# The attention-to-FFN seam of a fused cross-attention + ternary FFN kernel: residual add of the last two token tiles moved to TensorE, output scales moved to GpSimd, and a new instruction order

### What is the reference?

```
x = x + attn(layernorm(x), ctx_512, Wq, Wkv, Wout)      # 16 heads of 16, causal; only the first 56 context rows count
y = layernorm(x)
gate = silu(qlinear(y, w_gate)); up = qlinear(y, w_up)  # I = 1024
x = x + qlinear(gate * up, w_down)

def qlinear(x, w):
    ws = mean(abs(w)) + 1e-5; wq = clip(round(w / ws), -1, 1)
    xs = max(abs(x), axis=-1) / 127 + 1e-5; xq = clip(round(x / xs), -128, 127)
    return (xq @ wq.T) * xs * ws
```

### What does the change do?

1. **The last two tiles' residual.** For t = 5 and 6 (SUM_TILES) TensorE adds x: an identity product with x_sb opens the accumulation in the op's bank. bn_stats reads the bank, and ScalarE copies the bank into x_sb behind both silus of that slot. GpSimd's normalisation waits for that copy. VectorE's add for these tiles is gone.
2. **Scales.** Both s_out products go from VectorE to GpSimd: the one for gate and up behind the token rounding, the one for down behind the rounding of h.
3. **The seam.** op of tile 5 goes from slot 8 to slot 9. In slots 3, 5 and 8 aT stands behind tr on TensorE and behind the exponentials on ScalarE. XQ_SLOTS puts the xqT of tiles 0 and 1 one slot later, of tile 2 two slots later and of tile 3 one slot later.
4. **The end.** In slot 16 the down projection of tile 5 stands ahead of the transposes of tile 6. VectorE rounds both halves of tile 6. FINISHER gives tile 2 to VectorE and tile 3 stays with ScalarE and GpSimd.
5. **The beginning and the attention.** One warming product less; the second half of wkvT later; in slot 0 xT of tile 1 ahead of k. ScalarE takes xT 0, wqT and the sum of magnitudes of w_up (2.28 us of VectorE in slot 3 before), VectorE takes the reads of kT, xT 5, woT, xT 6 and two q. The k widening on GpSimd moves to slots 0 and 2. The rounding signs on ScalarE move: three of them stand in slot 6.

```diff
-OP_SLOTS = [3, 4, 5, 6, 7, 8, 10]
+OP_SLOTS = [3, 4, 5, 6, 7, 9, 10]
 AMAX_SLOTS = [4, 5, 6, 7, 8, 10, 11]
-XQ_SLOTS = [5, 6, 7, 9, 11, 12, 13]
+XQ_SLOTS = [6, 7, 9, 10, 11, 12, 13]
-ABS_SLOTS = {(0, 'scalar'): [0], (3, 'scalar'): [2], (3, 'vector'): [1]}
-MEAN_SLOTS = [1, 4, 4]
+ABS_SLOTS = {(0, 'scalar'): [0], (1, 'scalar'): [1], (3, 'scalar'): [2]}
+MEAN_SLOTS = [1, 3, 4]
-SIGN_SLOTS = [3, 4, 5, 5, 6, 6]
-WARM_MORE = {('ctxT', 0): 1, ('wkvT', 1): 3}
+SIGN_SLOTS = [4, 5, 5, 6, 6, 6]
+WARM_MORE = {('wkvT', 0): 3}
+SUM_TILES = [5, 6]
+AT_BEHIND = [3, 5, 8]
-SUB_BEHIND = {0: 3, 1: 4, 2: 4, 3: 4}
+SUB_BEHIND = {0: 4, 1: 1, 2: 9, 3: 3}
-WIDENINGS = {0: [], 1: [(1, 1, 1)], 2: [(1, 1, 0)], 3: [(1, 0, 1), (1, 0, 0)]}
+WIDENINGS = {0: [(1, 1, 0)], 1: [], 2: [(1, 1, 1), (1, 0, 1), (1, 0, 0)], 3: []}
- ('gpsimd', 'gpsimd'), ('vector', 'gpsimd')]
-FINISHER = ['gpsimd', 'gpsimd', 'gpsimd', 'gpsimd', 'vector', 'vector', 'vector']
+ ('gpsimd', 'gpsimd'), ('vector', 'vector')]
+FINISHER = ['gpsimd', 'gpsimd', 'vector', 'gpsimd', 'vector', 'vector', 'vector']
...
+                    if t in SUM_TILES:
+                        wait_read(pool, ("op", t))
                     normalise(NT + t, t, y_sb[:, t % 2, :], yn_ready)
+            def gate_up_scales(s):
+                if s in AMAX_AT:
+                    t = AMAX_AT[s]
+                    pool.wait_ge(y_scale_ready, t + 1)
+                    wait_read(pool, ("mean", 0), ("mean", 1))
+                    nc.gpsimd.tensor_tensor(s_out[:, 0:2, t], w_scale[:, 0:2], s_tok[:, 0, t:t + 1].to_broadcast([P, 2]),
+                                            ALU.mult).then_inc(gu_scale_ready, 1)
+            def down_scales(s):
+                t = s - GU0
+                if 0 <= t < NT:
+                    pool.wait_ge(h_scale_ready, t + 1)
+                    wait_read(pool, ("mean", 2))
+                    nc.gpsimd.tensor_tensor(s_out[:, 2, t:t + 1], s_tok[:, 1, t:t + 1], w_scale[:, 2:3],
+                                            ALU.mult).then_inc(dn_scale_ready, 1)
...
+            def read_sum(s):
+                if s in OP_AT and OP_AT[s] in SUM_TILES:
+                    t = OP_AT[s]
+                    n = misc_no[("op", t)]
+                    act.wait_ge(stats_ready, NT + t + 1)
+                    copy(x_sb[:, t, :], MI[n % NB][:, 0:C]).then_inc(misc_read[n % NB], 1)
...
             def second_stats(s):
                 if s in OP_AT:
                     t = OP_AT[s]
+                    if t in SUM_TILES:
+                        n = misc_no[("op", t)]
+                        dve.wait_ge(misc_written, n + 1)
+                        nc.vector.bn_stats(stats[:, NT + t, :], MI[n % NB][:, 0:C]).then_inc(stats_ready, 1)
...
+                    whole = t in SUM_TILES
+                    if whole:
+                        mm(bank[:, 0:C], ident[:, :], x_sb[:, t, :], start=True, stop=False)
                     for a in range(HALVES):
                         last = mm(bank[:, 0:C], attnT[:, a, P * t:P * t + P], woT[:, a, :],
-                                  start=(a == 0), stop=(a == HALVES - 1))
+                                  start=(a == 0 and not whole), stop=(a == HALVES - 1))
...
-                transpose_gated(s)
-                down_projection(s)
+                if s == HT0 + NT - 1:
+                    down_projection(s)
+                    transpose_gated(s)
+                else:
+                    transpose_gated(s)
+                    down_projection(s)
```

More of the change, by code:

```diff
@@ L138, in xattn_ffn @@
         at_last = [("aT", NP - 1)] if s == NP else []
-        for job in at_jobs + tr_jobs + misc[s] + op_jobs + pv_jobs + at_last + ht_jobs + dn_jobs:
+        first_jobs = tr_jobs + at_jobs if s in AT_BEHIND else at_jobs + tr_jobs
+        last_jobs = dn_jobs + ht_jobs if s == HT0 + NT - 1 else ht_jobs + dn_jobs
+        for job in first_jobs + misc[s] + op_jobs + pv_jobs + at_last + last_jobs:
             misc_no[job] = len(misc_no)
@@ L553, in _ @@
                 round_gated(s, 1)
+                down_scales(s)
                 add_residual(s)
@@ L638, in _ @@
             for s in range(NT_SLOT0, SLOTS):
-                if s == NT_SLOT0:
+                if s == NT_SLOT0 and s not in AT_BEHIND:
                     read_attention(s - 2)
                 exponentials(s)
+                if s == NT_SLOT0 and s in AT_BEHIND:
+                    read_attention(s - 2)
                 read_misc_banks(s, 0, None)
@@ L646, in _ @@
                 silu_gate(s, 1)
+                read_sum(s)
                 read_gated(s)
@@ L747, in add_attention @@
             def add_attention(s):
-                if s in OP_AT:
+                if s in OP_AT and OP_AT[s] not in SUM_TILES:
                     t = OP_AT[s]
@@ L1129, in _ @@
                 scores(s)
-                transpose_attention(s - 2)
+                if s not in AT_BEHIND:
+                    transpose_attention(s - 2)
                 transpose_scores(s)
+                if s in AT_BEHIND:
+                    transpose_attention(s - 2)
                 misc_products(s)
```

34 lines of the change are left out of this document (15 added, 19 removed).

### Where does the old version spend its time?

How to read it: one execution, slowest core, us unless ns; L and a number is a source line. 1 busy time by engine, 2 the same in 40 slices (tenths; PEclk the granted TensorE clock), 3 DMA queues, 4 the chain that set the end, 5 groups by cost and what they waited for, 6 DMA issues and landing times.

```text
span 89.6 us, 2477 instructions
## 1 busy us (share of the span) xinstructions
PE 79.8 (89%) x908; PEld 56.7 (63%) x908; DVE 71.2 (79%) x176; ACT 54.2 (60%) x96; POOL 50.5 (56%) x106
## 2 busy tenths in 40 slices
PE   4999999999999999999999994999764979998580
PEld 1367655788787887879778774745232646765360
DVE  4738988894695898989489994668999999999650
ACT  0610345699179859825969642978382869886400
POOL 5630378639708974669479626080648646559610
PEclk9999999999999999999999999999999999999999
DMA  1788999810000000028009090000000000101133
GB/s 27 215 269 258 320 377 368 334 48 0 7 0 11 4 0 0 0 58 187 0 13 228 19 215 0 7 0 0 0 0 0 0 0 4 59 11 55 59 117 117
DMA packets 11747, 7.59 MB, mean 85 GB/s; under 512 B 6552, under 2 KB 11480, under 8 KB 11736
## 3 DMA queue, kind: packets, MB, share of 16 engines
q1 hardware_dynamic: 11068, 6.93, 26.1%
q10 hardware_dynamic: 668, 0.51, 1.9%
HBM read 4.95 MB, written 0.92 MB: 65 GB/s over the span
## 4 chain that ended last, share of the span: by engine, by line
PE 69%; DVE 16%; ACT 6%; issue 3%; POOL 2%; POOLq 1%; DVEq 0%; ACTq 0%
PE bank L898 35%; PE sc L898 20%; PE bank L1029 7%; DVE h_sb L810 5%; DVE amax L817 4%; PE bank L1053 3%; ACT tern L596 2%; PE bank L1110 2%; ACT v_wide L569 1%; DVE shifted L724 1%; POOLq L145 1%; PE bank L965 1%; ACT pT L384 1%; PE bank L957 1%; ACT wf_sb L616 1%
## 5 line engine op out<-in xcount | busy, mean ns | idle before, releaser
L898 PE MATMUL sc<-wT,xqT 128*128 128x512 bf16 x56 | 13.9, 380 | 3.0 <-DVE h_sb L810 3.0
L307 POOL TENSOR_SCALAR wf_sb<-h_sb,r_tok 128x512 f32<-128x512 f32 x13 | 9.1, 715 | 10.0 <-DVE r_tok L831 10.0
L616 ACT ACTIVATE wf_sb<-sc,s_out 128x512 f32<-128x512 f32 x14 | 9.7, 689 | 5.5 <-PE sc L898 2.7
L810 DVE SCALAR_TENSOR_TENSOR h_sb<-sc,s_out,wf_sb 128x512 f32<-128x512 f32 x14 | 9.9, 740 | 1.1 <-ACT wf_sb L616 1.1
L457 POOL TENSOR_SCALAR veps<-mv 128x1 f32<-128x1 f32 x13 | 2.5, 190 | 14.3 <-DVE mv L678 9.4
L898 PEld LDWEIGHTS sc<-wT,xqT 128*128 128x128 bf16 x56 | 4.9, 98 | 8.9 <-DVE h_sb L810 5.0
L715 DVE TENSOR_REDUCE mx<-sc 128x16 f32<-128x896 f32 x8 | 8.7, 1088 | 2.1 <-PE sc L898 2.0
L898 PEld LDWEIGHTS bank<-v_wide,pT 128*64 128x64 f32 x256 | 8.1, 138 | 2.4 <-issue 2.2
L898 PE MATMUL bank<-v_wide,pT 128*64 128x34 f32 x256 | 9.0, 225 | 0.1
L817 DVE TENSOR_REDUCE amax<-h_sb 128x1 f32<-128x1024 f32 x7 | 8.5, 1220 | 0.2
L724 DVE TENSOR_TENSOR shifted<-sc,mx 128x896 f32<-128x896 f32 x8 | 8.7, 1083 | 0.1
(11 more groups left out here) (109 smaller groups left out, 167.6 us busy)
## 6 DMA issues: line engine op xcount, KB each, us to landing
wf_sb<-in_L_ffn_w_gate_dram SPq DMA_DIRECT2D x1, 1024.0 KB, 8.9
wf_sb<-in_L_ffn_w_up_dram SPq DMA_DIRECT2D x1, 1024.0 KB, 10.9
wf_sb<-in_L_ffn_w_down_dram SPq DMA_DIRECT2D x1, 1024.0 KB, 13.0
out_dram<-k_wide SPq DMA_DIRECT2D x7, 128.0 KB, 1.7
x_sb<-in_x_dram SPq DMA_DIRECT2D x1, 512.0 KB, 6.5
wq_sb<-in_L_xattn_Wq_dram ACTq DMA_DIRECT2D x1, 256.0 KB, 3.6
x_sb<-in_x_dram SPq DMA_DIRECT2D x1, 256.0 KB, 3.5
wo_sb<-in_L_xattn_Wout_dram SPq DMA_DIRECT2D x1, 256.0 KB, 9.1
```

The costliest lines, as they stand in the source:

```text
L307: ops.tensor_scalar(h_int[:, t % 2, c, :], h_sb[:, t % 3, GC * c:GC * c + GC], r_tok[:, 1, t:t + 1], CODED, ALU.mult, ALU.add).then_inc(hi ...
L616: nc.scalar.activation(g_sb[:, t % 2, GC * c:GC * c + GC], SC[:, j % 4, :], ACT.Silu, scale=s_out[:, 0, t:t + 1]).then_inc(silu_ready, 1)
L810: nc.vector.scalar_tensor_tensor(h_sb[:, t % 3, cols], SC[:, j % 4, :], s_out[:, 1, t:t + 1], g_sb[:, t % 2, cols], ALU.mult, ALU.mult).th ...
L898: return nc.tensor.matmul(*a, **k)
```

### How fast was the old version?

| | |
|---|---|
| median of 3 runs | 91.86 us (91.49 to 92.05) |
| the profiled execution, its own time | 91.38 us |
| its span from first to last instruction | 89.6 us |
| busy: TensorE matmul / weight load | 79.8 / 56.7 us |
| busy: VectorE / ScalarE / GpSimd | 71.2 / 54.2 / 50.5 us |

### What happened to the run time?

Run time went down by 1.6%.

The changed kernel took 90.38 us (median of 4 runs, 89.89 to 90.44), the kernel before 91.85 us (median of 4 runs beside it, 91.49 to 92.05). The ratio is 0.9844, with a 95% interval of 0.9802 to 0.9887: faster by 1.1 to 2.0%. The forecast was 89.7 with a range of 88.3 to 91.3. The profiled execution took 90.43 us, its span 88.7. The direction and the main cause came as forecast. Of the forecast gain of 2.1 us the runs show 1.47. What is missing is missing late: 0.15 us up to the last inverse scale (r_tok), and 0.70 between it and the last add.

What follows compares the result with a forecast made beforehand. Engines wait in turn at the seam; TensorE and VectorE are full from slot 12. Terms -0.2, -1.35, +0.5, -0.5, -0.05, +0.2, -0.65 gave -2.05, called -2.1: 89.3 from the profile, 89.8 from the median, taken 89.7; range 88.3 to 91.3 us.

Steps and rivals of the forecast that it cites:

- part 2: Seam, slot 8: tr directly behind pv, first silu 1.7 us earlier, h of tile 0 (second half) 1.55 earlier.
- Rival 1: Seam: a delay behind the table load, 1.38 us more, holds the first silu; 91.1 us, chance 0.05.
- part 3: Slots 9 to 11: h of tile 1 1.05 us earlier, of tile 2 1.55, of tile 3 about 1.6.
- Rival 2: Slots 10 and 11: VectorE waits for y_sb from GpSimd, 0.55 us an s_out; 90.8 or 91.0 us, chance 0.16.
- Rival 5: Identity product and second bank reader cost TensorE and ScalarE what VectorE saves; 91.8 us, chance 0.03.
- part 1: Beginning and attention: 0.2 us gained in sum, bounds +0.5 and -0.8; warming product 0.22, xqT 0.11.
- Rivals 3 and 4: VectorE bounds slots 0 to 5, 93.0 us, chance 0.09; slots 0 to 7 give 0.8, 89.0 or less, chance 0.12.
- part 4: Slots 12 to 14: three s_out save 0.06 us each, finishing tile 2 costs 0.42; last inverse scale 1.4 earlier.
- part 5: End: second rounding 0.48 us on VectorE instead of 0.98 on GpSimd; last add 2.07 earlier, 0.65 from the end.

Runs made afterwards that it cites:

- old seam: Changed kernel with aT ahead of tr in slot 8 and op of tile 5 back in slot 8: 91.83 us, ratio 0.9987 to the kernel before.
- the order alone: Changed kernel with only aT ahead of tr again in slot 8, op of tile 5 staying in slot 9: 92.19 us, ratio 1.0008.
- old beginning: Changed kernel with the tables of before for beginning and attention, XQ_SLOTS as changed: 90.31 us, ratio 0.9871.
- two adds: Changed kernel with adds ahead, plus tile 2 finished by ScalarE and GpSimd again: 89.58 us, ratio 0.9761.
- adds ahead: Changed kernel with GpSimd's residual add put ahead of its down scale: 89.63 us, ratio 0.9774.
- old order of the end: Changed kernel with the last transposes ahead of the down product of tile 5 again: 90.72 us, ratio 0.9882.
- scales on VectorE: Changed kernel with both s_out products moved back from GpSimd to VectorE: 90.36 us, ratio 0.9817.
- x by VectorE: Changed kernel with VectorE adding x for tiles 5 and 6 again, statistics from SBUF: 90.91 us, ratio 0.9893.

### Why was the prediction right, and where it was not?

**The seam (part 2): right, to 0.1 us.** tr directly behind pv, silu 1.62 us earlier, h of tile 0 1.55. The old seam shows that all of the kernel's gain hangs on it, and the order alone that it is the order that does it. What the prediction did not see is that moving op of tile 5 without the new order uncovers a second hole of 0.73 us, and that the clock can fall behind the two (in the profile to 0.50; a mean of 0.98 in four of ten executions). Rival 1, a delay behind the table load, is out.

**Slots 9 to 11 (part 3): right.** h of tiles 1, 2 and 3 within 0.04 us of the forecast gains. The run with VectorE's add prices the sum on TensorE at 0.5 us. Rival 2 needed 0.55 us for a scale on GpSimd; it is 0.19 to 0.20, and VectorE does not wait for y_sb. Rival 5 is out too.

**Beginning (part 1): near in size, its source not shown.** The two terms left standing there are 0.22 and 0.11, which make 0.33; the sum took 0.2. The xqT's 0.11 is borne out: 0.13 is seen between slots 2 and 7, and the run with the old beginning keeps it. The warming product's 0.22 lies ahead of slot 2, and undoing it changes nothing that a median shows. Rivals 3 and 4 are out.

**Slots 12 to 14 (part 4): 0.11 short, with both terms off.** The gain is 1.56 at h of tile 3, 1.59 at h of tile 5 and 1.25 at the last r_tok: 0.31 down, where 0.2 was forecast. The scales gave 0.03 of their 0.18. Between the starts of r_tok and h, where the down scale stood, it was 0.14 us (77.43 to 77.57) and is 0.11 (76.15 to 76.26): most of the scale lay under its neighbours. Tile 2's add cost 0.34 where the sum had 0.42, and the run with two adds gives 0.35 back.

**The end (part 5): the step that failed.** "Rounding began at 83.67 and now begins at 82.2. [...] done at 83.1" left 1.03 us from the start of r_tok (83.47 less 1.4) to the end of the pair; it was 1.59 (82.50 to 84.09), 0.56 more. From there to the last add it was 1.99 for 1.85, 0.14 more. With the 0.15 missing up to r_tok that is the whole of the missing 0.85. The term was the pair of roundings, taken at two free VectorE operations of 0.48 directly behind r_tok. It costs 0.88 where nothing disturbs it (adds ahead), 1.14 with GpSimd's add of tile 3 beside it, and 0.29 of idle time more in front.

The prediction also looked at the wrong end of the pair. It is the first rounding that the chain hangs on: in ten of the thirteen profiles, all but the old order of the end and the two with tile 2 back on GpSimd, the last add starts 2.38 us behind the end of the first rounding, whatever the second does. That end comes 0.52 us behind r_tok's where nothing disturbs it (scales on VectorE), 0.77 with the idle time alone (adds ahead), and 1.03 with the change. And the add does more than slow it. In all eight profiles in which the first rounding starts while GpSimd is at an add or a rounding, it ends 0.28 us behind the end of GpSimd's operation, whether it started 0.01 us behind the start of that (x by VectorE) or 0.26 (the change). The second rounding behind it takes its usual 0.47. That looks like a wait for GpSimd's operation, more than like a slower rate; no run was made to tell the two apart.

The warning stood in the earlier trace rows: 0.98 for a rounding beside the other engine. The prediction used that row for what would leave GpSimd, and did not ask what GpSimd would do in that time instead: its add, set back behind a scale that waits for s_tok. The Trainium skill (GPSIMD Engine Reference, Specifications) says that GpSimd's SBUF interfaces are shared with VectorE, with contention when VectorE runs in a two-port mode or with two SBUF inputs. That VectorE's work gets longer beside GpSimd's agrees with the trace: 1.14 us for 0.88, and 0.79 for the 0.48 of one rounding. In which mode VectorE ran no row shows.

**The time itself.** 89.7 was 0.7 low, and 0.85 of the sum did not come. Against that, the medians differ by 1.47 and the stages from slot 2 on by only 1.22; the rest lies in the start, where single profiles differ by 0.8 us with the clock and cannot say.

### What carries over to other kernels?

Before an operation is given to an idle engine, look at what stands behind it in that engine's queue: here a scale of 0.19 us that waits for the last maximum held back a 0.72 us add and put it beside the rounding that the end hangs on, and turning two lines round gained 0.3 us on the chain and 0.7 on the median. Ask also which one of several like operations the chain passes through: moving the other one gains nothing. In an in-order queue, put first what waits for nothing (tr before aT), and keep something in a hole of TensorE when its filler is moved away, or the clock may fall behind it. Compare stages from a mark behind the start, not from zero, when the start runs at a clock that varies.
